# Image rows summed and finished before the last attention output, and two weight pieces' low halves made in the scan's front

### What does this kernel compute?

```python
def tok_ref(x, gamma, beta, W, b):                 # image rows
    tokens = patchify(shifted_concat(x), 16)
    return einsum('bnd,de->bne', layernorm(tokens, gamma, beta), W) + b
def txt_ref(...):                                   # text rows
    for l in range(4):
        a = band_attention(heads(h @ Wq[l] + bq[l]), heads(h @ Wk[l] + bk[l]), heads(h @ Wv[l] + bv[l]), mask)
        h = layer_norm(h + a @ Wo[l] + bo[l], ln1_s[l], ln1_b[l])
        f = gelu(h @ W1[l] + b1[l])
        h = layer_norm(h + f @ W2[l] + b2[l], ln2_s[l], ln2_b[l])
    return h
h = concatenate([tok_ref(...), txt_ref(...)], axis=1)
h = h + attn_ref(layernorm(h))      # u, v = x @ Wi + bi; conv of u; dt, B, C from u; scan over time; * sigmoid(v); @ Wo
h = h + ffn_ref(layernorm(h))       # slots, two expert layers, back to the rows
```

### What was edited?

In the fourth layer (`l + 1 == L`), TensorE forms the image sums right after the transposed input of unit 2, before the last attention output, and into bank 0 in place of bank 7; VectorE finishes the image rows right before the last attention residual; TensorE waits for that before the second product of unit 1 writes bank 0. ScalarE makes the high halves of weight piece 7 after the last GELU in place of before it. VectorE makes the low halves of piece 6 (both parts) in the scan's front, where those of piece 7 stood, and those of piece 7 after the first convolution.

```diff
                 def image_sums():
-                    pe.wait_ge(f_g, 2 * B * (L - 1) + 1)
-                    pe.wait_ge(s_xl, 2 * B * L)
-                    pe.wait_ge(s_xadd, B * L)
-                    image.final_products(pe, bank[5], bank[7])
+                    pe.wait_ge(f_g, 2 * B * (L - 1) + 2)
+                    image.final_products(pe, bank[5], bank[0])
...
                     ffn_x_transposed(g + 2)
+                    if l + 1 == L:
+                        image_sums()
                     image_products(l, 0)
                     project_o(g + LAST)
                     ffn1(g + 2)
                     ffn2(g)
                     ffn_x_transposed(g + 3)
+                    if l + 1 == L:
+                        pe.wait_ge(image.out, 1)
                     ffn2(g + 1)
                     image_products(l, 1)
-                    if l + 1 == L:
-                        image_sums()
                     ffn1(g + 3)
...
                     gelu(g + 2)
-                    if l != image.N_BATCHES - 1:
+                    if l < image.N_BATCHES - 1:
                         ssm_weights.make_high(act, 2 * l + 1)
                     if l + 1 < L:
                         x_high(attn_nth(g + B))
                     gelu(g + 3)
+                    if l + 1 == L:
+                        ssm_weights.make_high(act, 2 * l + 1)
...
                     x_low(ffn_nth(g + 2))
+                    if l + 1 == L:
+                        image.finish(dve, bank[5], bank[0])
                     residual(g + LAST)
...
                     ffn_norm(g)
-                    ssm_weights.make_low(dve, 2 * l, 0)
+                    if l + 1 < L:
+                        ssm_weights.make_low(dve, 2 * l, 0)
                     ffn_residual(g + 1)
                     gelu_low(g + 2)
                     ffn_norm(g + 1)
                     if l < image.N_BATCHES:
                         image.add(dve, bank[5], l)
-                    else:
-                        image.finish(dve, bank[5], bank[7])
-                    ssm_weights.make_low(dve, 2 * l, 1)
                     if l + 1 < L:
+                        ssm_weights.make_low(dve, 2 * l, 1)
                         x_low(attn_nth(g + B))
                     else:
                         gelu_low(g + 3)
...
                     for part in range(2):
-                        ssm_weights.make_low(dve, ssm_weights.N_PIECES - 1, part)
+                        ssm_weights.make_low(dve, ssm_weights.N_PIECES - 2, part)
                     dve.wait_ge(s_set, 2)
                     for k in range(KC):
                         front_conv(0, k)
+                    for part in range(2):
+                        ssm_weights.make_low(dve, ssm_weights.N_PIECES - 1, part)
                     front_low(0)
```

### Where does the old version spend its time?

The page is one execution under the profiler, slowest core; times in us unless marked ns, Lnnn a source line. Parts: engine busy times, 40 slices in busy tenths (PEclk is TensorE's granted clock), DMA queues, the critical chain, the costliest instruction groups (busy, mean ns, idle before and its releaser), DMA issues. The chain is left out here.

```text
span 432.3 us, 10539 instructions; the slowest of 8 cores (426.0 to 432.3 us)
## 1 busy us (share of the span) xinstructions
PE 356.2 (82%) x4047; PEld 257.9 (60%) x4047; DVE 325.2 (75%) x757; ACT 225.5 (52%) x485; POOL 181.1 (42%) x198
## 2 busy tenths in 40 slices
PE   0275868888979989889989884989989977989996
PEld 0263747876759868679767663556656544544353
DVE  2676686697888888797878788888999887791332
ACT  1336685666876859768478663266634213220131
POOL 4232573217551144722154522744778763650100
PEclk9988798899998999989999999898999995986978
DMA  6599996258167084440610300000000000000001
GB/s 142 101 217 114 225 242 164 81 108 187 60 169 186 6 170 177 125 117 3 129 24 4 93 3 10 2 0 0 2 0 3 2 0 0 2 0 2 0 0 47
DMA packets 18707, 31.53 MB, mean 73 GB/s; under 512 B 3274, under 2 KB 12209, under 8 KB 18402
## 3 DMA queue, kind: packets, MB, share of 16 engines
q1 hardware_dynamic: 18078, 29.24, 29.3%
q10 hardware_dynamic: 388, 1.24, 1.2%
q0 software_dynamic: 192, 0.39, 0.5%
HBM read 30.25 MB, written 0.50 MB: 71 GB/s over the span
## 5 line engine op out<-in xcount | busy, mean ns | idle before, releaser
L1258 POOL TENSOR_TENSOR shift<-key_bias,neg_max 128x384 bf16<-128x384 bf16 x64 | 56.5, 913 | 59.0 <-DVE neg_max L1059 59.0
L2083 POOL TENSOR_TENSOR y<-y,products 128x328 f32<-128x328 f32 x48 | 60.2, 1254 | 42.2 <-DVE products L2004 41.4
L1554 PE MATMUL quad<-u,wC 128*128 128x328 f16 (+1 forms) x240 | 45.4, 324 | 8.5 <-DVE products L2004 8.2
L1803 ACT ACTIVATE decay<-dt,a_neg 128x326 f32<-128x326 f32 x48 | 26.9, 565 | 48.5 <-DVE factors L2021 47.9
L1554 PE MATMUL quad<-u,wB 128*128 128x328 f16 (+1 forms) x240 | 43.6, 315 | 2.1 <-DVE products L1987 2.1
L2004 DVE TENSOR_TENSOR products<-quad,factors 128x656 f32<-128x656 f32 x45 | 36.8, 817 | 8.5 <-PE quad L1554 8.4
L2021 DVE TENSOR_TENSOR_SCAN factors<-decay,products 128x328 f32<-128x328 f32 x48 | 40.1, 836 | 0.1
L1554 PEld LDWEIGHTS quad<-u,wC 128*128 128x128 f16 (+1 forms) x240 | 22.4, 103 | 25.9 <-DVE products L2004 14.2
L888 ACT ACTIVATE probsT<-txt_scores 128x768 f32<-128x768 f32 x32 | 26.0, 811 | 19.7 <-PE txt_scores L675 18.9
L1554 PEld LDWEIGHTS quad<-u,wB 128*128 128x128 f16 (+1 forms) x240 | 24.2, 101 | 14.3 <-DVE products L1987 2.4
L1059 DVE TENSOR_REDUCE neg_max<-txt_scores 128x6 f32<-128x768 f32 x32 | 29.0, 947 | 3.3 <-PE txt_scores L658 3.3
(11 more groups left out here) (317 smaller groups left out, 894.1 us busy)
## 6 DMA issues: line engine op xcount, KB each, us to landing
w_raw<-in_w SPq DMA_DIRECT2D x12, 192.0 KB
w_raw<-in_w SPq DMA_DIRECT2D x4, 576.0 KB
stage<-in_wB SPq DMA_DIRECT2D x12, 192.0 KB
tok_w<-in_tok_w SPq DMA_DIRECT2D x2, 1152.0 KB, 10.8
stage<-in_wC SPq DMA_DIRECT2D x12, 192.0 KB
w_qkv_raw<-in_wqkv SPq DMA_DIRECT2D x9, 240.0 KB
tok_xT<-in_tok_xT SPq DMA_DIRECT2D x2, 912.0 KB, 13.0
w_raw<-in_w SPq DMA_DIRECT2D x4, 384.0 KB
```

Source lines behind the costliest of these rows:

```text
L1258: nc.gpsimd.tensor_tensor(shift[:, r], key_bias[:, g % B:g % B + 1, :].to_broadcast([P, 3, S]), neg_max[:, r].unsqueeze(2).to_broadcast([P ...
L1554: last = nc.tensor.matmul(bank[:, 0:W2T], w[0:r, piece, a, at], u16[0:r, j, b, :], start=(k == 0), stop=(k == len(PASSES) - 1))
L1803: nc.scalar.activation(decay[:, n % 2, :, 1:], dt[:, j, segment(n)].rearrange("p (s t) -> p s t", s=2)[:, :, 1:], ACT.Exp, scale=a_neg[:, ...
L2083: nc.gpsimd.tensor_tensor(total, total, cstate_of(m), ALU.add).then_inc(s_acc, 1)
```

### How fast was the old version?

| | us |
|---|---|
| median of 3 runs | 434.97 (434.79 to 436.85) |
| profiled execution | 434.06 |
| its span, slowest core (5) | 432.3 |
| spans of the 8 cores | 426.0 to 432.3 |
| PE / DVE / ACT / POOL busy | 356.2 / 325.2 / 225.5 / 181.1 |
| last feed-forward norm of the text stage starts | 268.23 |
| first VectorE instruction of the scan stage | 269.00 |

### What did the forecast say?

The prediction took VectorE's work list to bound the end of the fourth text layer: 3.4 us off less 1.1 back gives 2.3, with about 0.1 more in the scan's front, so 2.2 to 2.3 us: 432.7 us, range 431.7 to 434.2.

### What happened to the run time?

Run time went down by 1.2%.

The changed kernel took 431.51 us (median of 4, the kernel before 435.19 beside it): a ratio of 0.9875, 95% interval 0.9826 to 0.9924. Measured again later it took 429.99 us against 436.18, ratio 0.9856 (0.9806 to 0.9906). A program on all eight cores has executions in a slower state (one of the four here, 451.87 us): the medians count every execution, the ratios and the mean spans only the fast ones, here 426.86, 430.31 and 432.72 us. It is faster by 1.2 to 1.4%, 5 to 6 us. The forecast was 432.7 us, 0.5%.

What follows compares the result with a forecast made beforehand.

Steps and rivals of the forecast that it cites:

- the term that it put at nothing: Scan stage behind its front, to the kernel's end: no change in time was counted there.
- the first term: End of the fourth text layer: 3.4 us off VectorE's list less 1.1 us back, so 2.3 us off.
- the second: Scan's front: moved weight halves fill VectorE's 1.76 us wait for ScalarE's casts, about 0.1 us more.
- The end of the text stage: Fourth text layer's end: VectorE's list ends the stage; 3.42 us leave it, last residual 1.1 to 1.2 us later.
- The scan's front: Before the first scan step: a weight half pair fills VectorE's 1.76 us wait behind the first convolution, about 0.1 us more.
- The rival: Late last residual sets the text stage's end, extra halves cost the front 1.8 us: about 436.3 us; chance of slower 0.04.

### Why was the prediction wrong?

**The main cause.** The changed kernel is 1.2 to 1.4% faster, some 5 to 6 us. About 2.1 us of it is VectorE's shorter list at the end of the text stage (2.85 us) less what the scan's front took back (0.75 us). The larger part of the rest is TensorE's clock in the scan stage and behind it, in code that the change does not touch: it stood at 1.2 GHz for less time, 20.2 and 26.0 us on the mean of two profiles of the changed kernel in place of 31.7, and from the first scan step to the end a core took 133.49 and 135.47 us where it took 137.35, so 3.9 and 1.9 us less. The mean span of the eight cores is 6.9 and 5.6 us shorter in these profiles; the 0.9 and 1.9 us that remain lie ahead of the end of the text stage, where the kernels are the same and profiles differ by up to 4 us.

The prediction added up 2.3 us at the end of the text stage less 0.1 us in the scan's front, and took everything behind the front as unchanged, without a reason. That is the step that failed: the term that it put at nothing was 1.9 to 3.9 us. The sum of 2.2 to 2.3 us did meet the 2.1 us of the two stages, but by luck: the first term was 0.55 us too small and the second 0.65 us too small, and the two misses cancel.

**What shows that it is the clock.** With idle matmuls in two waits of TensorE (1.70 us while VectorE forms statistics, 3.49 us while it waits for GpSimd and works on what came), and nothing else changed in the kernel before, the granted clock of the stretch behind rose from 0.84 to 1.00, from the first scan step to the end it took 132.2 us on the mean in place of 137.3, and the kernel took 431.2 us against 436.0. With the same matmuls in the changed kernel it was 132.1: where the clock is held up, the change gains nothing there. Two cores of one execution of the changed kernel took 131.6 and 137.3 us for the same instructions, at clocks of 0.95 and 0.84 in the same stretch. And over the 64 cores of all profiles that time is 125.4 us plus 0.38 us for each us at the low clock, within 0.4 us as a rule, whichever kernel they ran (an estimate fitted to them): by it 11.5 and 5.7 us less at the low clock are worth 4.4 and 2.2 us, beside the 3.9 and 1.9 measured.

The kernels' own times bear this out less sharply: with both waits filled the changed kernel took 425.5 us against 431.2, and its cores were 3.4 us shorter on the mean (standard error 1.1), where the stages leave 2.1.

**What puts the clock higher after the change** is shown only in part. 0.9 us of added fills on VectorE in the front of the kernel before, which take nothing away, left the kernel's time where it was (ratio 0.999, 0.9946 to 1.0034), with the part behind 1.4 us shorter (135.9 on the mean of one profile). So a shift of the work against the clock's falls seems enough to change what they cost. The place of the first scan step alone does not decide it, as cores of one execution differ, and nor does the clock in the front: two cores of the changed kernel with the full clock 22 to 18 us ahead of the first scan step took 137.0 and 136.8 us, and one with 0.66 there, in the kernel with the image part alone, took 130.2. With the image part alone moved the ratio was 0.9979 (0.9933 to 1.0025), with the weight halves alone 0.9961 (0.9916 to 1.0007), with most cores at 136.9 to 137.4 us; both together gave 0.9856 and 0.9875, a gain of 1.25 to 1.44% where the two parts add up to 0.6%; that difference is about as large as the 95% noise of the comparison. Part of it is in the front: with one part moved, a clock that stayed low there took 1.0 to 1.2 us of the 1.4 or 1.75 us gained before it, on 15 of 16 cores, and on three cores of the second profile with both. Why the low stretch lies as it does in each kernel and core stays open. "TensorE: Matmul & The Clock Gate" of the Trainium skill (section What's actually happening) says that the clock gate judges activity in a window that is free-running and does not reset when a kernel starts. That cores of one execution differ (131.6 and 137.3 us) agrees with it; no run here shows the gate's inside.

**The end of the text stage: right mechanism, size off.** The forecast had 3.4 us off VectorE's list, and 1.1 to 1.2 us back as the image sums would delay the last attention output by 0.3 us and the finish on VectorE would delay the last attention residual. Measured: the image sums on TensorE ended in its idle time with no delay of the last attention output (3.97 us after the fourth layer's first reciprocal, 3.98 before), so the finish could start sooner and the residual came only 0.8 us later. A wait of 0.44 us ahead of the next residual, for the second product, vanished since VectorE got there later, and a new one of 0.23 us came. 3.42 + 0.44 - 0.80 - 0.23 is 2.83, and the stage ended 2.85 us sooner. VectorE's list did set the end, though not quite as forecast: before, VectorE had no wait for the last feed-forward product, only gaps of 0.51 and 0.50 us ahead of the last two norms, which the change leaves as they are. The parts measured alone gave 1.4 us for the image rows and 1.75 us for the weight halves.

**The scan's front: a term missed.** The forecast had 0.1 us here, as the weight halves that moved behind the first convolution fill a wait of 1.76 us of VectorE. They did fill it, to within 0.02 us. But they slow GpSimd's bias additions (5.87 us for two that took 4.13), which then run under VectorE's next low halves and stretch them from 0.50 to 0.80 us each and the convolution behind them from 0.81 to 0.97: 0.75 us more in the front. On every core of every kernel the low halves took 0.78 to 0.80 us where GpSimd's additions ran beside them and 0.50 where they had ended. (The three cores of the second profile with low halves of 0.50 us lost 1.2 us in the front by the low clock instead.) The wait had been empty for VectorE, not for the memory path that it shares with GpSimd.

**The rival** was a slower kernel, at 436.3 us, with the late last residual setting the end of the text stage and the front paying the full 1.8 us for the weight halves. Neither happened: the text stage ended 2.85 us sooner, and the front paid 0.75 us. How 436.3 us comes from these two steps is not worked out, and 1.8 us in the front alone would be more than its 1.3 us.

### What carries over to other kernels?

Work moved off the engine that sets a stage's end gave 2.85 us of its 3.42, and filling an idle slot cost 0.75 us through the neighbour that shares the operands' memory: before a slot is called free, look at what runs on the neighbour in it. Before a change of 0.5% is forecast, look at where TensorE's clock is low behind it: here waits of 1.7 and 3.5 us led to low stretches that were worth 5 us, and changes of 1 to 3 us ahead of them changed how much of that was paid. Compare the clock and the length of the stages behind the change core by core, over all cores and not by picked ones, and try the change with those waits filled, so that its own gain stands alone.

### What did the runs show of the hardware that was not expected?

Cores of one execution, with the same instructions, took 131.6 to 137.3 us for the same 30% of the kernel, and over all kernels that time followed the time at the low clock, 0.38 us for each us of it, to within 0.4 us as a rule. Work of 0.9 us added ahead of it had no cost that could be measured. Twenty idle matmuls, 4.6 us of TensorE's time in two of its waits, made the kernel before shorter by 1.1% (interval 0.1 to 2.0%), and the changed one took 425.5 us with them and 430.0 without. A VectorE subtraction of two 128x328 operands took 0.78 to 0.80 us beside GpSimd's additions, on 22 cores, and 0.50 us without them, on 42.
